# A state-space block, attention and routed experts on one core: attention and expert slots in one block, first score maxima computed in the state-space tail, odd slots' weights issued by ScalarE

## The chip, the cores and the metric

The kernel is one program on 1 core of a Trainium2 chip. The metric is device time in microseconds (us) of one execution; the median of 3 runs of the kernel before is 885.46 us (885.44 to 886.73). The trace comes from another execution, taken by the hardware profiler; differences are worked out within it.

## The reference

The input is X, 8 batches of 512 tokens with 128 features. Three parts follow one another:

```python
# 1  state space (4 heads of 64, state 64, causal convolution of 4 taps)
z, xBC, dt = split(X @ W_in.T);  xBC = silu(conv(xBC) + conv_b);  dt = softplus(dt + dt_bias)
h = h * exp(-dt * exp(A_log)) + dt * B * x;  y = C . h + D * x
x1 = layernorm(2 * X + rms_norm(y * silu(z)) @ W_out.T)
# 2  attention, 16 heads of 8, over the 512 tokens of a batch
x2 = x1 + softmax(q k^T / sqrt(8)) v @ w_proj
# 3  each token goes to one of 8 experts (argmax of its logits), 128 -> 512 -> 128
xn = layernorm(x2);  e = argmax(xn @ gate_w + gate_b)
out = layernorm(x1 + x2 + gelu(xn @ w1[e]) @ w2[e])
```

(The last line stands for the residuals and the norms around the expert part; the constant parts are folded into weights by the kernel.)

## The kernel before, in words

Three functions run one after the other, each in a block of its own. At the end of a block every engine drains and all meet at a barrier.

**mamba_phase** (0 to 280 us) takes the 8 batches as a software pipeline. For each engine a call of `batches` lists stages in the order in which that engine issues them, each with a lag of 0, 1 or 2 batches. In the last two steps there is no new batch: only stages with lag 1 or 2 remain, for batches 6 and 7. On PE these are `outputs` (L383, L387), `project_out` (L397), the sums of squares (L401), `turn` (L409: transposes of the normalised rows) and `project_qkv` (L416: values, L423: q and k). VectorE (DVE) has the gate (L610), the norm and the split of q and k into bf16 parts (`rests` L644, `other_parts` L650). ScalarE (ACT) has `normed` (L468), `affine` (L491) and `kept` (L500). SP stores q, k and v to DRAM (L280), and ends by waiting until all has landed. Ahead of the batches there is a set-up: SP issues constants (L238), DVE scales taps and weights (L514, L517), and a chain of small steps (L526 to L544 on DVE, L435 to L441 on ACT) makes the decays, for which PE waits (L307) before its first convolution (L313).

**attention_phase** (280 to 762 us) takes 8 batches in 4 groups of 4 heads. For a group, PE computes the scores first for their row maxima (`scores`, L938: two tiles of 128x512 at a time in one of two banks, `s_ps`); DVE takes each pair's negated maxima (`maxima`, L1140); POOL splits them into three bf16 parts (`split_max`, L1308 to L1314); PE turns them into rows (`max_rows`, L966); ACT copies the rows (L1093); SP puts them into 12 extra rows of `q_st` by a DMA (L871), against which `k_st` has rows of ones for the head's own three (`own_row`). Then `scores_t` (L947) gives the transposed scores with the maximum already subtracted, ACT takes the exponential (L1081) and PE multiplies with the values (L958). The maxima run two groups ahead. So before the first `scores_t` the block computes 16 pairs of score tiles with their maxima, and loads q and k (L860, L862), `own_head` (L885), `own_row` (cast by DVE, L1132; written by L890) and its constants (L896, L899). Later parts give each token's logits, its expert and its place, and POOL scatters rows of 128x257 (the normalised row, the token's number and the residual) to a region of scratch per expert (L1341). At the end POOL waits until the scatters have landed; then the block ends.

**expert_phase** (771 to 887 us) takes 40 slots of 128 rows of one expert, eight buffers deep. `pipeline` lists stages with lags in slots. SP loads a slot's rows (L1460) and its first weights `w_k` (L1467), one after the other (the first two weights are loaded by ACT, L1520). PE has `turn` (L1478), `up` a slot later (L1486, 8 matmuls with L1496's form) and `down` two later (L1496); ACT `affine` (L1508) and `gelu` (L1515); DVE makes the scatter's index (`put`, L1531 and L1534, lag 4), adds the residual and takes mean and variance (L1543 to L1550, lag 3) and normalises (`norm`, L1557, lag 5); POOL takes the root for two slots at once (`rsqrt`, L1572, lag 4) and scatters each slot to the output (L1579, lag 5).

Of the kernel before, what the change touches and what calls it, by code (L numbers as in the profile page):

```python
# [5 lines left out]
F32 = mybir.dt.float32  # L6
# [26 lines left out]
EPS = 1e-5  # L33


def mamba_phase(nc, sem, d, keep):

    with ExitStack() as ctx:
# [15 lines left out]
        conv_row = sb("conv_row", [P, KC, Q * P])  # L54
# [10 lines left out]
        zeros = sb("zeros", [P, P])  # L65


        NC = B * MH * J
        dt_bias = sb("dt_bias", [P, MH])
        a_log = sb("a_log", [P, MH])  # L70
        a_pos = sb("a_pos", [P, MH])
        dt_raw = sb("dt_raw", [P, NC])
        dt_abs = sb("dt_abs", [P, NC])
        dt_exp = sb("dt_exp", [P, NC])
        dt_ln = sb("dt_ln", [P, NC])
        dt_um1 = sb("dt_um1", [P, NC])
        dt_isz = sb("dt_isz", [P, NC])
        dt_lnz = sb("dt_lnz", [P, NC])
        dt_div = sb("dt_div", [P, NC])
        dt_rec = sb("dt_rec", [P, NC])  # L80
        dt_num = sb("dt_num", [P, NC])
        dt_l1p = sb("dt_l1p", [P, NC])
        dt_tok = sb("dt_tok", [P, B, MH + 1, J])
        dt_a = sb("dt_a", [P, NC])
        decay_tok = sb("decay_tok", [P, NC])
        decay_row = sb("decay_row", [P, P])
        decay_cut = sb("decay_cut", [P, P])
        decay_cum = sb("decay_cum", [P, P])
# [10 lines left out]
        seg = sb("seg", [P, MH, T])  # L99
# [5 lines left out]
        y_gate = sb("y_gate", [P, 2, Q, T])  # L105
        y_sq = sb("y_sq", [P, Q, T])
# [24 lines left out]
        xt_in = [sem(f"xt_in{b}") for b in range(B)]  # L131
# [53 lines left out]

        passed_dve = keep["passed"]["dve"]
        passed_sp = keep["passed"]["sp"]

        N_CONST = 0
        N_SET = 3 + Q + KC + 2  # L190

        def batches(eng, *stages):

            def step(b, r, p):
                for lag, stage in stages:
                    q = (p - lag) % 2
# [22 lines left out]
        def _(sp):  # L219
# [3 lines left out]
                (conv_row[:].rearrange("p k c -> p (k c)"), d["conv_row"].partition_broadcast(P)),  # L223
# [7 lines left out]
                (ident[:], d["ident"]),  # L231
            ] + [(d_skip[HD * (h % 2):HD * (h % 2) + HD, h // 2:h // 2 + 1], d["D"][h:h + 1].partition_broadcast(HD))
# [57 lines left out]
            batches(sp, (1, load_x), (0, load_decays), (0, move_c), (2, store))  # L290
# [4 lines left out]
        def _(pe):  # L295
# [14 lines left out]
            def conv_tile(b, n, tile):  # L310
# [4 lines left out]
                mm.then_inc(in_proj, 1)  # L315

# [53 lines left out]
            def outputs(b, r, p):  # L370

                for q in range(Q):
# [7 lines left out]
                    for c in range(J):  # L380
                        for k in range(2):
# [10 lines left out]
            def project_out(b, r, p):  # L392

                pe.wait_ge(gate_done, Q * (b + 1))
                for j in range(J):
                    for q in range(Q):
                        mm = pe.matmul(bank_y[0][:, j * D:(j + 1) * D], y_gate[:, p, q, j * P:(j + 1) * P], w_outn[:, q],  # L397
                                       start=(q == 0), stop=(q == Q - 1))
                pe.wait_ge(sq_sum, b + 1)
# [12 lines left out]
            def project_qkv(b, r, p):  # L412
# [5 lines left out]
                mm.then_inc(v_mm, 1)  # L418
                pe.wait_ge(z_done, 2 * up_to(b + 3))
                for n in range(2):  # L420
                    if n == 1:
                        pe.wait_ge(conv_silu, 3 * up_to(b + 3))
# [3 lines left out]
            batches(pe, (0, project_x), (0, project_z), (1, states), (0, project_bc), (2, turn), (1, outputs),  # L426
                    (2, project_qkv), (0, turn_x), (1, project_out), (0, chunks))

        @block.scalar
        def _(act):  # L430
# [62 lines left out]
            def first_parts(b, r, p):  # L493
# [4 lines left out]
                for n in range(2):  # L498
# [3 lines left out]
            batches(act, (0, take_x), (0, take_z), (2, normed), (0, first_tap), (2, affine), (0, take_bc), (2, kept),  # L502
                    (2, first_parts), (1, squares), (2, second_parts))

        @block.vector
        def _(v):
# [139 lines left out]
            def other_parts(b, r, p):  # L646

                for n in range(2):
# [3 lines left out]
            batches(v, (0, taps), (1, gate), (0, weigh), (2, rests), (0, scans01), (1, mean_square), (0, scan2), (0, scan3),  # L652
                    (1, add_x), (0, weigh_seg), (2, other_parts), (0, carry))

        @block.gpsimd
        def _(pool):
            pool.memset(neg_half[:], -0.5).then_inc(set_pool, 1)
            pool.wait_ge(set_pool, 1)
# [35 lines left out]
            batches(pool, (2, root_ms), (1, to_chunk_end), (2, root_var), (1, add_squares), (0, carry_c))  # L694


def attention_phase(nc, sem, d, keep):
# [4 lines left out]
    with ExitStack() as ctx:  # L702
# [19 lines left out]
        zero16 = sb("zero16", [P, J * HG])  # L722
        q_st = sb("q_st", [P, 2, AH, T], BF16)
        k_st = sb("k_st", [P, 2, AH, T], BF16)
        own_head = sb("own_head", [HG * NP, HG])
        own_row = sb("own_row", [HG * NP, HG, T], BF16)
        v_tok = sb("v_tok2", [P, 2, T])
        v_st = sb("v_st", [P, 2, J, AH, 32])
        neg_max = sb("neg_max", [P, 2, J, HG])
        max_rest = sb("max_rest", [P, 2, 2, J, HG])  # L730
        max_part = sb("max_part", [P, 2, J, HG, NP], BF16)
        max_row = sb("max_row", [HG * NP, 2, T], BF16)
# [48 lines left out]
        end_done = sem("end_done")  # L781
# [5 lines left out]
        qk_in = [sem(f"qk_in{g}") for g in range(NG)]  # L787
        own_in = sem("own_in")
        own_set = sem("own_set")
        v_in = [sem(f"v_in{p}") for p in range(2)]  # L790
        v_spread = sem("v_spread")
        row_in = [sem(f"row_in{p}") for p in range(2)]
        s_mm = sem("s_mm")
        s_max = sem("s_max")
        mx_parts = sem("mx_parts")
        mx_tr = sem("mx_tr")
        mx_row = sem("mx_row")
# [31 lines left out]

        def batches(eng, body):  # L830
# [20 lines left out]
        def _(sp):  # L851
# [4 lines left out]
            def load(b, p, g):  # L856

                cols = slice(HG * g * T, HG * (g + 1) * T)
                for n in range(NP):
                    sp.dma_start(q_st[R * n:R * n + R, p].rearrange("p i t -> p (i t)")[:, cols],  # L860
                                 q_d[bass.ds(b, 1), DK * n:DK * n + R, cols].rearrange("o r c -> (o r) c")).then_inc(qk_in[g], 16)
                    sp.dma_start(k_st[R * n:R * n + R, p].rearrange("p i t -> p (i t)")[:, cols],  # L862
# [6 lines left out]
            def rows(b, g, p):  # L869
                sp.wait_ge(mx_row, NG * b + g + 1)  # L870
                sp.dma_start(q_st[KS:KM, p, HG * g:HG * g + HG],  # L871
# [6 lines left out]
            def clear_ends():  # L878

                sp.wait_ge(end_done, 1)  # L880
# [4 lines left out]
            sp.dma_start(own_head[:], d["own_head"]).then_inc(own_in, 16)  # L885
            load(0, 0, 0)
            load_v(0, 0)
            sp.wait_ge(set_dve, 1)
            for p in range(2):
                sp.dma_start(k_st[KS:KM, p].rearrange("p (g i) t -> p g (i t)", g=NG),  # L890
                             own_row[:].rearrange("p i t -> p (i t)").unsqueeze(1).broadcast_to([HG * NP, NG, HG * T])
                             ).then_inc(own_set, 16)
            for g in range(1, NG):
                load(0, 0, g)
            for to, of in consts:
                sp.dma_start(to, of).then_inc(const_in, 16)  # L896
            rows(0, 0, 0)
            for to, of in route_consts:
                sp.dma_start(to, of).then_inc(route_in, 16)  # L899
            sp.wait_ge(set_pool, 1)  # L900

            def body(b, p, r, first, last):
                for g in range(NG):
                    if g < NG - 1:
                        rows(b, g + 1, p)
                    elif not last:
                        rows(b + 1, 0, 1 - p)
                    if not last:
# [11 lines left out]
                    if last and g == 1:  # L920
                        clear(slice(E * REG, E * REG + E * P), E, RC)
# [3 lines left out]
            sp.wait_ge(w_exp_in, 16)  # L925
            sp.wait_ge(zero_in, 16 * (1 + E))

        @block.tensor
        def _(pe):
            def scores(b, g, i, u, p, r):  # L930

                n = 2 * HG * NG * b + 2 * HG * g + 2 * i + u
# [750 lines left out]
```

## Time and profile before

| what | before |
|---|---|
| median of 3 runs | 885.46 us (885.44 to 886.73) |
| the profiled execution's own time | 889.11 us |
| its span in the trace | 887.3 us |
| granted TensorE clock, mean over the span | 0.91 |
| PE / DVE / ACT / POOL busy, share of the span | 87% / 68% / 54% / 25% |

The profiled execution stands 3.65 us above the median; its span is 1.8 us shorter than its own time. The shares are averages over three parts with different limits: PE is busy nearly all the time inside the batches of parts 1 and 2, and idle in the two passages between the parts. So the passages, the last part and the chains in them are read each for itself: the stretches by windows, then each engine's instructions in order of time. In a row of the timeline the number in brackets is the idle time ahead of the instruction and what ended it; "xN" rows hold N instructions of one form, from the first one's start.

### The profile page before, as it was taken

The numbers are of one execution on the slowest core, as the hardware profiler recorded it, in microseconds if no ns is written. First come the engines' busy times: TensorE is split into PE (matmuls) and PEld (weight loads), VectorE is DVE, ScalarE is ACT, GpSimd is POOL, SyncE is SP. The second block draws the span as 40 slices with busy tenths as digits, with TensorE's granted clock in tenths as the row PEclk, the third lists the DMA queues.
The fourth block names the chain that finished last, engine by engine and source line by source line (L and its number), as shares of the span: only waits on it lengthen the run. The fifth ranks groups of instructions, "written<-read, shape, count | busy, mean of one in ns | idle before, by whom it ended". The sixth has DMA issues, their size and how long they took to land. (4 is left out here: it accounts for less than half of the span.)

```text
span 887.3 us, 16416 instructions
## 1 busy us (share of the span) xinstructions
PE 773.9 (87%) x4489; PEld 383.9 (43%) x4490; DVE 603.8 (68%) x1200; ACT 474.7 (54%) x859; POOL 223.3 (25%) x330
## 2 busy tenths in 40 slices
PE   6799999999563899999999999999999984099993
PEld 6345555555441123333333333333333322098882
DVE  1366887788833877888877888878888823146663
ACT  2222344444322177777776777777877872054441
POOL 0014433334421101112203022031220302125554
PEclk9887999999765599999999999999999996589997
DMA  5332154443314521122221221222211600466661
GB/s 160 121 81 66 61 155 154 136 118 122 101 68 107 102 71 46 43 71 56 69 59 54 69 71 51 58 58 64 82 48 51 170 4 24 111 182 187 191 189 44
DMA packets 52565, 81.52 MB, mean 92 GB/s; under 512 B 10560, under 2 KB 32448, under 8 KB 51488
## 3 DMA queue, kind: packets, MB, share of 16 engines
q1 hardware_dynamic: 48832, 73.04, 29.7%
q0 software_dynamic: 2816, 6.84, 2.3%
q10 hardware_dynamic: 864, 1.05, 0.4%
q8 instruction: 19, 0.31, 0.1%
q14 instruction: 34, 0.28, 0.1%
HBM read 57.28 MB, written 19.55 MB: 87 GB/s over the span
## 5 line engine op out<-in xcount | busy, mean ns | idle before, releaser
L1140 DVE TENSOR_REDUCE neg_max<-s_ps 128x2 f32<-128x1024 f32 x256 | 307.2, 1223 | 72.7 <-PE s_ps L938 67.3
L1081 ACT ACTIVATE p_t<-t_ps 128x512 f32<-128x512 f32 x512 | 294.6, 595 | 101.4 <-PE t_ps L947 84.4
L947 PE MATMUL t_ps<-q_st,k_st 84*128 84x512 bf16 x512 | 197.6, 388 | 7.0 <-ACT p_t L1081 5.0
L938 PE MATMUL s_ps<-k_st,q_st 72*128 72x512 bf16 x512 | 161.5, 399 | 15.5 <-DMA k_st<-scratch_k 12.3
L958 PE MATMUL pv_ps<-p_t,v_st 128*32 128x512 f32 x1024 | 139.0, 615 | 1.3 <-ACT p_t L1081 1.0
L947 PEld LDWEIGHTS t_ps<-q_st,k_st 84*128 84x128 bf16 x512 | 50.0, 99 | 173.4 <-ACT p_t L1081 137.8
L1308 POOL TENSOR_TENSOR max_part<-neg_max,zero 128x16 bf16<-128x16 f32 x32 | 7.8, 242 | 328.1 <-DVE neg_max L1140 328.1
L938 PEld LDWEIGHTS s_ps<-k_st,q_st 72*128 72x128 bf16 x512 | 47.7, 100 | 60.9 <-DVE neg_max L1140 19.4
L313 PE MATMUL bank_a<-xt,w_tap 128*128 (+4 forms) x128 | 62.1, 642 | 0.0
L448 ACT ACTIVATE x_conv<-bank_a,conv_b 128x512 f32<-128x512 f32 x16 | 11.0, 687 | 76.9 <-PE bank_a L313 76.9
L1579 POOL DMA_INDIRECT out<-fin,put x40 | 39.9, 996 | 41.8 <-DVE put L1534 40.1
L1508 ACT ACTIVATE x_t<-xt_ps,ln_b,ln_w 128x128 f32<-128x128 f32 x40 | 18.3, 458 | 54.8 <-PE xt_ps L1478 54.8
L564 DVE TENSOR_TENSOR_SCAN seg<-decay_bc,ident 128x512 f32<-128x512 f32 x32 | 46.5, 1500 | 0.0
L1486 PE MATMUL h_ps<-x_t,w_k 128*128 128x128 f32 x320 | 46.1, 289 | 0.0
L1496 PE MATMUL y_ps<-w_all,h_t 128*128 x320 | 45.9, 287 | 0.0
L1341 POOL DMA_INDIRECT scratch_rows<-row_cur,dest x32 | 31.7, 992 | 43.5 <-issue 43.5
L958 PEld LDWEIGHTS pv_ps<-p_t,v_st 128*32 128x32 f32 x1024 | 20.6, 108 | 50.4 <-issue 48.1
L1486 PEld LDWEIGHTS h_ps<-x_t,w_k 128*128 128x128 f32 x320 | 40.5, 198 | 1.4 <-issue 0.6
L1496 PEld LDWEIGHTS y_ps<-w_all,h_t 128*128 128x128 f32 x320 | 39.6, 194 | 1.8 <-issue 0.5
L313 PEld LDWEIGHTS bank_a<-xt,w_tap 128*128 128x128 f32 x128 | 25.9, 208 | 31.0 <-issue 30.4
L680 POOL TENSOR_TENSOR y_sq<-y_sq 128x512 f32<-128x512 f32 x8 | 10.1, 1266 | 112.3 <-ACT y_sq L486 112.3
L667 POOL TENSOR_TENSOR c_cum<-c_two,cum_bc 128x512 f32<-128x512 f32 x16 | 27.3, 1726 | 42.7 <-DMA c_two<-bc_conv 42.7
(180 smaller groups left out, 1003.2 us busy)
## 6 DMA issues: line engine op xcount, KB each, us to landing
w_k<-in_w SPq DMA_DIRECT2D x38, 256.0 KB, 2.8
q_st<-scratch_q SPq DMA_DIRECT2D x96, 96.0 KB
k_st<-scratch_k SPq DMA_DIRECT2D x96, 96.0 KB
decay_bc<-scratch_decay SPq DMA_DIRECT2D x8, 1024.0 KB, 5.9
rows<-scratch_rows SPq DMA_DIRECT2D x40, 128.5 KB, 2.5
scratch_q<-part SPq DMA_DIRECT2D x40, 128.0 KB, 1.7
cum_bc<-scratch_cum SPq DMA_DIRECT2D x16, 256.0 KB, 6.9
scratch_k<-part SPq DMA_DIRECT2D x24, 128.0 KB, 1.7
```

The costliest lines, as they stand in the source:

```text
L313: mm = pe.matmul(bank_a[n % 2][:, late:T], w_tap[:, k, tile * P:(tile + 1) * P], xt[:, bass.ds(b * T, T - late)], start=(late == 0), stop= ...
L564: v.tensor_tensor_scan(seg[:, h], decay_bc[:, p, h], ident[:], 0.0, ALU.mult, ALU.add).then_inc(seg_scan, 1)
L667: pool.tensor_tensor(c_cum[:, q], c_two[:, p], cum_bc[:, p, q], ALU.mult).then_inc(c_cum_done, 1)
L938: mm = pe.matmul(s_ps[u][:, j % 2], q_st[0:KS, p, HG * g + i, j * P:(j + 1) * P], k_st[0:KS, p, HG * g + i], start=True, stop=True)
L947: pe.matmul(t_ps[i % 2][:], k_st[0:KM, p, HG * g + i, m * P:(m + 1) * P], q_st[0:KM, p, HG * g + i], start=True, stop=True).then_inc(st_mm, 1)
L958: mm = pe.matmul(pv_ps[32 * i:32 * i + 32, :], v_st[:, p, m, HG * g + i], p_t[:, (HG * m + i) % NPT], start=(m == 0), stop=(m == J - 1), t ...
L1081: act.activation(p_t[:, (HG * m + i) % NPT], t_ps[i % 2][:], ACT.Exp, scale=SCALE).then_inc(exp_done, 1)
L1140: v.tensor_reduce(neg_max[:, g % 2, 2 * u:2 * u + 2, i], s_ps[u][:], AX_X, ALU.max, negate=True).then_inc(s_max, 1)
L1341: pool.indirect_dma_start(d["rows"], bass.IndirectOffsetOnAxis(dest[:, j:j + 1], 0), row_cur[:, j], None).then_inc(rows_out, 16)
L1486: mm = pe.matmul(h_ps[u % 2][:, c * P:(c + 1) * P], w1_k[u % W][:, c * P:(c + 1) * P], x_t[u % 2][:], start=True, stop=True)
L1496: mm = pe.matmul(y_ps[u % 2][:, 0:D], h_t[u % 2][:, c * P:(c + 1) * P], w2[:, bass.ds(e, 1), c].rearrange("p o n -> p (o n)"), start=(c == ...
L1579: pool.indirect_dma_start(out, bass.IndirectOffsetOnAxis(put_u[u][:], 0), fin[u][:], None).then_inc(fin_out[u], 16)
```

## The change

1. **Early maxima.** 24 score tiles of batch 0 (12 of the first 16 pairs) are computed in the last two steps of mamba_phase, one tile at a time in two of its banks: `early_scores` on PE (L355), `early_maxima` on DVE (L741), then for group 0 the split on POOL, the rows on PE (L372), the copy on ACT and the DMA on SP. ACT loads q and k of groups 0 and 1 at the start of the last but one step (12 DMAs, `early_load`); SP writes `own_row` to three `k_st` tiles and loads group 2 (9 DMAs). `own_head` becomes one more constant of mamba_phase, and its cast to `own_row` (12x2048) stands on DVE between L517's and L526's steps. Attention begins with the 4 pairs that are left; its constants are issued behind the first rows.
2. **One block.** The expert part (`expert_slots`) follows in attention's block. POOL doesn't wait for its scatters there; SP does (`rows_out`, `zero_in`), just before it loads the first rows. The first eight slots' weights are loaded ahead of that, even ones by SP and odd ones by ACT, into `k_st`'s tiles; rows go to `q_st`'s tiles, and banks of attention are reused.
3. **Slots.** From slot 8 on, odd slots' first weights are issued by ACT, between `affine` and `gelu`; SP issues two rows and one weight for each pair. POOL's scatter comes two slots behind `rsqrt` in its order; DVE's `norm` comes 3 steps behind `add` (2 before), and `put` in the step of `add`.

Core of the diff:

```diff
+            def early_scores(first, last):
+                for s in range(first, last):
+                    g, i, j = s // 16, s // 4 % 4, s % 4
...
+                    else:
+                        pe.wait_ge(early_max, s - 1)
+                    pe.matmul((bank_g, bank_h)[s % 2][:], q_st[g][0:KS, i, j * P:(j + 1) * P], k_st[g][0:KS, i],
+                              start=True, stop=True).then_inc(early_mm, 1)
...
-            batches(pe, (0, project_x), (0, project_z), (1, states), (0, project_bc), (2, turn), (1, outputs),
-                    (2, project_qkv), (0, turn_x), (1, project_out), (0, chunks))
+            batches(pe, (0, project_x), (0, project_z), (1, states), (0, project_bc), ("end", beside_turn), (2, turn),
+                    ("end", behind_turn), (1, outputs), (2, project_qkv), ("end", behind_qkv), (0, turn_x), (1, project_out),
+                    ("end", behind_out), (0, chunks))
...
+            def early_loads(n):
+                if n == 0:
+                    act.wait_ge(qk_out, (KR + NP) * 16 * (B - 3))
+                    for g in range(2):
+                        early_load(act, g)
...
                 v.tensor_scalar(w_outn[:, q], w_out[:, q], norm_w[:, q:q + 1], 0.5, ALU.mult, ALU.mult).then_inc(set_dve, 1)
+            v.tensor_copy(own_row[:], own_head[:].unsqueeze(2).broadcast_to([HG * NP, HG, T])).then_inc(set_dve, 1)
...
+            def early_maxima(first, last):
+                for s in range(first, last):
+                    g, i, j = s // 16, s // 4 % 4, s % 4
+                    v.wait_ge(early_mm, s + 1)
+                    v.tensor_reduce(neg_max[:, g, j:j + 1, i], (bank_g, bank_h)[s % 2][:], AX_X, ALU.max, negate=True
+                                    ).then_inc(early_max, 1)
...
-            for g in range(2):
-                for i in range(HG):
-                    if g == 1 and i == 2:
-                        max_rows(0, 0)
-                    for u in range(2):
-                        scores(0, g, i, u, 0, 0)
-            pe.wait_ge(const_in, N_CONST)
-            pe.wait_ge(own_set, 16 * 2)
+            for n in range(EARLY, 4 * HG):
+                scores(0, n // (2 * HG), n // 2 % HG, n % 2, 0, 0)
+            pe.wait_ge(own_set, 16 * 3)
...
-            pool.wait_ge(rows_out, 16 * J * B)
...
+        sp.wait_ge(counted, 11)
+        for k in range(0, U, 2):
+            load_w1(k)
+        sp.wait_ge(counted, 12)
+        sp.wait_ge(zero_in, 16 * (1 + E))
+        sp.wait_ge(rows_out, 16 * J * B)
+        for k in range(NSLOT):
...
+            sp.dma_start(rows[k % U], d["rows"][bass.ds(row, P)]).then_inc(rows_in[k % U], 16)
+            if k >= U and k % 2 == 0:
+                load_w1(k)
...
-            pipeline(v, (4, index), (3, add), (5, norm))
+        pipeline(v, (3, no_row), (3, add), (3, put), (3, stats), (6, norm), (3, spread), (3, variance))
...
-            pipeline(pool, (4, rsqrt), (5, scatter))
+        pipeline(pool, (0, rsqrt), (2, scatter))
```

PE in the last step of mamba_phase (batch 7), now: `early_scores` are the L355 rows, L477 is `turn`, L484 and L495 are `project_qkv`.

```order
L355 MATMUL bank_h<-k_st0_0,q_st0_0 128x512 [waits early_max]
L477 MATMUL bank_t1<-ident4,x1_n 128x128 [waits xb_done,n1_done]
L477 MATMUL bank_t1<-ident4,x1_n 128x128 x3
L355 MATMUL bank_g<-k_st0_0,q_st0_0 128x512 [waits early_max]
L355 MATMUL bank_h<-k_st0_0,q_st0_0 128x512 [waits early_max]
L355 MATMUL bank_g<-k_st0_1,q_st0_1 128x512 [waits early_max,qk_in1]
L484 MATMUL bank_t0<-w_qkv,xln_t 128x128 [waits xln_done]
L484 MATMUL bank_t0<-w_qkv,xln_t 128x128 x3
L355 MATMUL bank_h<-k_st0_1,q_st0_1 128x512 [waits early_max]
L355 MATMUL bank_g<-k_st0_1,q_st0_1 128x512 [waits early_max]
L495 MATMUL bank_a1<-xln_t,w_qkv 128x512 [waits z_done]
L355 MATMUL bank_h<-k_st0_1,q_st0_1 128x512 [waits early_max]
```

Before, L409, L416 and L423 follow one another there; now six score tiles stand between the turn and the last product of `project_qkv`, each behind a wait for a maximum of DVE.

PE at the start of attention, now: the four pairs that are left (`s_ps`), then the first `scores_t`.

```order
L1050 MATMUL s_ps0<-k_st0_1,q_st0_1 128x512 x2
L1050 MATMUL s_ps1<-k_st0_1,q_st0_1 128x512 x2
L1050 MATMUL s_ps0<-k_st0_1,q_st0_1 128x512 [waits s_max]
L1050 MATMUL s_ps0<-k_st0_1,q_st0_1 128x512
L1050 MATMUL s_ps1<-k_st0_1,q_st0_1 128x512 [waits s_max]
L1050 MATMUL s_ps1<-k_st0_1,q_st0_1 128x512
L1059 MATMUL t_ps0<-q_st0_0,k_st0_0 128x512 [waits row_in0,own_set]
```

Before, 16 such pairs stand ahead of the first `scores_t`; twelve of them have moved into mamba_phase.

SP in the expert slots, now (k_st0_0 and k_st0_1 hold first weights, the q_st0 tiles rows):

```order
L1579 DMA q_st0_0<-scratch_rows 128x257
L1560 TENSOR_LOAD expert
L1560 ISA x2
L1564 ISA [waits up_mm]
L1564 DMA k_st0_0<-in_w1 128x512
L1573 TENSOR_LOAD slot_row
L1573 ISA x2
L1579 ISA [waits x3_done,put_done]
L1579 DMA q_st0_0<-scratch_rows 128x257
```

Before, SP alternates a slot's rows (L1460) and its weights (L1467); now a weight comes with every second slot's rows.

## Rows read from the trace of the kernel before

**Rows 1.** Windows: engines' busy time (count), granted clock, DMA share, GB/s.

```profile
core 0: us, PE busy (x) PEld busy (x) DVE busy (x) ACT busy (x) POOL busy (x), PEclk, DMA share, GB/s
232.00:280.00 48.00, 23.47 (x124) 15.10 (x124) 21.28 (x59) 14.64 (x30) 9.69 (x9) 0.61 0.19 67
280.00:310.00 30.00, 20.56 (x48) 3.74 (x48) 22.73 (x21) 3.87 (x6) 5.56 (x17) 0.50 0.57 110
690.00:700.00 10.00, 10.00 (x68) 4.48 (x64) 8.01 (x12) 7.76 (x15) 3.19 (x7) 1.00 0.86 251
800.00:850.00 50.00, 47.12 (x347) 41.94 (x346) 30.27 (x144) 21.51 (x41) 28.88 (x32) 1.00 0.66 189
```

**Rows 2.** Timeline, set-up of mamba_phase: SP, DVE and PE.

```profile
10.66 0.44 SPq L238 DMA_DIRECT2D ident<-in_ident  x1
...
17.05 0.48 DVE L517 TENSOR_SCALAR w_outn<-w_out,norm_w 128x128 f32<-128x128 f32 x2
18.39 0.29 DVE L526 TENSOR_TENSOR dt_raw<-bank_g,dt_bias 128x128 f32<-128x128 f32 x1 [0.87 <-PE bank_g L302]
...
24.18 0.45 PE L307 MATMUL bank_h<-ident,decay_tok 128*128 128x128 f32 x1 [5.83 <-ACT decay_tok L441]
```

**Rows 3.** Timeline, PE in the last two steps of mamba_phase.

```profile
267.32 1.11 PE L409 MATMUL bank_t<-ident,x_n 128*128 128x128 f32 x4 [8.22 <-ACT x_n L468]
269.30 2.08 PE L416 MATMUL bank_t<-w_qkv,xln_t 128*128 128x128 f32 x8 [0.87 <-ACT xln_t L491]
271.17 3.02 PE L423 MATMUL bank_a<-xln_t,w_qkv 128*128 128x512 f32 x4
```

**Rows 4.** Timeline, start of attention: SP, DVE and PE.

```profile
279.99 0.40 SPq L885 DMA_DIRECT2D own_head<-in_own_head  x1
...
281.40 2.95 DVE L1132 CAST own_row<-own_head 12x2048 bf16<-12x2048 f32 x1 [4.49 <-DMA own_head<-in_own_head]
...
286.15 1.89 PE L938 MATMUL s_ps<-k_st,q_st 72*128 72x512 bf16 x4 [11.97 <-DMA k_st<-scratch_k]
...
287.31 14.28 DVE L1140 TENSOR_REDUCE neg_max<-s_ps 128x2 f32<-128x1024 f32 x12 [2.63 <-PE s_ps L938]
...
305.09 0.63 PE L947 MATMUL t_ps<-q_st,k_st 84*128 84x512 bf16 x1
...
309.57 0.59 PE L966 MATMUL misc<-ident_bf,max_part 128*12 128x128 bf16 x4
```

**Rows 5.** Line L702 (attention's block ends), then timeline, SP's first slots.

```profile
L702 POOLq DRAIN  x1: 2691/2691/2691, 768.4 to 768.4; - x1
...
772.12 2.98 SPq L1460 DMA_DIRECT2D rows<-scratch_rows  x3
```

**Rows 6.** Timeline, slots while PE waits for nothing, then in the steady state.

```profile
784.17 1.06 PE L1486 MATMUL h_ps<-x_t,w_k 128*128 128x128 f32 x8
...
786.07 1.06 PE L1486 MATMUL h_ps<-x_t,w_k 128*128 128x128 f32 x8
...
820.26 0.34 SPq L1460 DMA_DIRECT2D rows<-scratch_rows  x1
...
822.40 1.03 POOL L1579 DMA_INDIRECT out<-fin,put  x1 [1.30 <-DVE put L1534]
...
822.65 0.34 SPq L1460 DMA_DIRECT2D rows<-scratch_rows  x1
822.97 0.33 PE L1478 MATMUL xt_ps<-ident,rows 128*128 128x128 f32 x1 [0.30 <-DMA rows<-scratch_rows]
```

**Rows 7.** Line L1467 (weights issued by SP): issue to landing.

```profile
DMA to landing us min/median/max: 2.5/2.8/3.3
```

**Rows 8.** Timeline, end of the slots: PE's last products, POOL's last scatter.

```profile
869.04 1.06 PE L1486 MATMUL h_ps<-x_t,w_k 128*128 128x128 f32 x8
...
869.93 2.20 PE L1496 MATMUL y_ps<-w_all,h_t 128*128 x16
...
881.25 0.96 POOL L1579 DMA_INDIRECT out<-fin,put  x1 [0.30 <-issue]
```

More of the change, by code:

```diff
@@ L64, in mamba_phase @@
         neg_half = sb("neg_half", [P, 2 * J])
-        zeros = sb("zeros", [P, P])
         NC = B * MH * J
+        seg = sb("seg", [P, MH, T])
+        set_up = seg[:].rearrange("p h (n c) -> p (h n) c", c=NC)
+        (dt_raw, dt_abs, dt_exp, dt_ln, dt_um1, dt_isz, dt_lnz, dt_div, dt_rec, dt_num, dt_l1p, dt_a,
+         decay_tok, decay_row, decay_cum, zeros) = (set_up[:, n] for n in range(16))
         dt_bias = sb("dt_bias", [P, MH])
@@ L130, in mamba_phase @@
         const_in = sem("const_in")
-        xt_in = [sem(f"xt_in{b}") for b in range(B)]
+        xt_in = keep["load_in"]
         w_in_in = sem("w_in_in")
@@ L195, in step @@
                 for lag, stage in stages:
+                    if lag == "end":
+                        if isinstance(b, int) and b >= B:
+                            stage(b - B)
+                        continue
                     q = (p - lag) % 2
@@ L828, in attention_phase @@
         N_ROUTE = 16 * len(route_consts)
+        slots = expert_slots(sem, sb, d, keep, out, q_st[0], k_st[0], s_ps, t_ps, neg_half, rows_out, zero_in)
         def batches(eng, body):
@@ L878, in clear_ends @@
             def clear_ends():
-                sp.wait_ge(end_done, 1)
+                sp.wait_ge(counted, 1)
                 for e in range(0, E, 2):
@@ L883, in clear_ends @@
                     clear(bass.ds(row, P), 1, RC)
-            sp.dma_start(own_head[:], d["own_head"]).then_inc(own_in, 16)
-            load(0, 0, 0)
             load_v(0, 0)
[L888 to L900, printed above, removed]
+            load(0, 0, 3)
             def body(b, p, r, first, last):
@@ L907, in body @@
                         rows(b + 1, 0, 1 - p)
+                    if first and g == 0:
+                        for at in [k_st[0][3]] + k_st[1]:
+                            sp.dma_start(at[KS:KM].rearrange("p i t -> p (i t)"), own_row[:].rearrange("p i t -> p (i t)")
+                                         ).then_inc(own_set, 16)
+                        for to, of in consts:
+                            sp.dma_start(to, of).then_inc(const_in, 16)
+                    if first and g == 1:
+                        for to, of in route_consts:
+                            sp.dma_start(to, of).then_inc(route_in, 16)
                     if not last:
@@ L924, in _ @@
             clear_ends()
[L925 to L926 removed]
+            slots["sp"](sp)
         @block.tensor
@@ L1020, in body @@
                     to = ahead(b, g, last)
+                    if first and g == NG - 1:
+                        pe.wait_ge(const_in, N_CONST)
+                        pe.wait_ge(own_set, 16 * 2 * NG)
                     for m in range(J):
@@ L1069, in _ @@
             rank_rows(B - 1)
+            pe.wait_ge(s_max, 2 * HG * NG * B - EARLY)
+            pe.wait_ge(exp_done, HG * J * NG * B)
+            pe.wait_ge(w_exp_in, 16)
+            slots["pe"](pe)
         @block.scalar
@@ L1122, in _ @@
             n2_copy(B - 1)
-            act.wait_ge(end_done, 1)
+            act.activation(warm[:], ident[:, 0:1], ACT.Gelu_apprx_tanh).then_inc(warmed, 1)
+            act.wait_ge(counted, 1)
             for e in range(1, E, 2):
@@ L1248, in _ @@
-            v.wait_ge(route_in, N_ROUTE)
+            for i in range(EARLY // 2 - HG, HG):
+                maxima(0, 1, i)
             def body(b, p, r, first, last):
@@ L1352, in body @@
                         second_norm(b - 1)
+                    if first and g == NG - 1:
+                        pool.wait_ge(route_in, N_ROUTE)
                     to = ahead(b, g, last)
```

609 lines of the change are left out of this document (345 added, 264 removed).

## The prediction

> **What bounds the kernel now.** I read the stretches first [rows 1]. They show that the two passages between the parts and the slots are what this change can reach. In 232 to 280 (the last two steps of the state space) PE is busy 23.5 of 48 us at a mean granted clock of 0.61; in 280 to 310 (attention's first maxima) it is busy, but at 0.50, the lower of its two levels (1.2 GHz). In the steady state of the slots PE is busy 47.1 of 50. That looks like a PE bound; the timeline says otherwise, and I read it next, passage by passage.
>
> At attention's start [rows 4] the chain is DVE's: twelve maxima back to back in 14.28 us, 1.19 each. From the block's first instruction (279.99) to the second group's rows on PE (309.57) pass 29.6 us, in which no exponential can run until near the end.
>
> In the slots [rows 6] PE's products follow one another every 1.90 us (784.17, 786.07) while the first loaded slots last. From 784.17 to the last slot's `up` at 869.04 [rows 8] there are 36 slots, so 2.36 each. What the steady state waits for is the rows' DMA, and behind it SP: rows are issued at 820.26 and 822.65, 2.39 apart, with one weight issue between, and PE's turn at 822.97 waits 0.30 for rows. A transfer lands 2.8 us after its issue [rows 7] and SP waits for none, so SP's two issues per slot, 1.2 us each, set the pitch. POOL's scatters wait 1.30 for DVE's index and norm as well.
>
> **The change, part by part.** Sums are made against the profiled execution, and the difference is carried over to the median; the profiled execution took 889.11, 3.65 more than the median of 885.46.
>
> *Set-up, +2.5.* The cast of `own_row` (2.95) [rows 4] now stands on DVE ahead of `dt_raw`, and one more constant of 0.44 ahead of both [rows 2]. L517 ends at 17.05 + 0.48 = 17.53; with 0.44 + 2.95 that is 20.92, against 18.39 for `dt_raw` now. The whole chain behind it ends in PE's wait of 5.83 us at 24.18, so nothing covers it. Bounds: 0 (the steps behind could absorb it) and 3.4 (no slack before 18.39).
>
> *Tail of the state space, +4.2.* A score tile costs PE 1.89 / 4 = 0.47 at the lower clock [rows 4]; a single tile's maximum costs DVE half a pair's, 0.6. Of 24 tiles most lie in PE's idle time, 24.5 us of the 48 [rows 1], the 8.22 us ahead of the turn above all [rows 3]. In the chain I count: tiles 2 to 5 inside `outputs`, 4 x 0.47 = 1.9; tiles 14 to 16, 1.4 in an idle 0.87 behind the turn, +0.5; 17 and 18 ahead of q and k, +0.9; 19 between them, +0.5. That is 3.8, and 0.4 is my estimate for waits for a maximum. Bounds: 0 (all in idle time), and 24 x 0.6 = 14.4 (each tile waits for the maximum two before it and nothing covers that). The 12 loads that ACT issues and the 9 of SP stand ahead of stages that wait for their input there; they are counted at nothing, and as part of the upper bound if that cover is missing.
>
> *Start of attention, -20.3.* Four pairs are left. Two pairs take PE 1.89; the fourth waits for two maxima, 0.95 + 2 x 1.19 = 3.3, and takes 0.95, so with 0.5 for a block's first instruction (estimate) the first `scores_t` comes at 4.8. From there to the second group's rows took 309.57 - 305.09 = 4.5, so 9.3 in place of 29.6. The loads of q and k lie in the passage before, and the constants go behind the first rows, where SP has nothing urgent. Bounds: -14.3 (only the twelve maxima) and -24.8 (the first `scores_t` directly followed).
>
> *Between attention and slots, -2.7.* POOL's drain of 2.69 us starts at 768.4 [rows 5], when the rows have landed; SP's first rows come at 772.12. Without a block's end SP can issue at about 768.4, and the first weights have landed by then. I take the drain alone; bounds 0 and -3.7.
>
> *Slots, -14.4.* SP now issues three transfers per two slots, 3 x 1.2 = 3.6, or 1.8 a slot, under PE's 1.90. ScalarE, busy 21.5 of 50 us [rows 1] or 1.03 per slot at 2.39, gets 0.6 more (an issue like SP's, every other slot); POOL has 28.9 of 50, or 1.38, and its 1.30 wait goes with the scatter a pair late; DVE has 1.45. So PE is next, at 1.90: 36 x 1.90 = 68.4 against 869.04 - 784.17 = 84.87, 16.5 less, of which I give back 2.0 for the loop's ends (chosen). The traffic rises from 189 to 189 x 2.39 / 1.90 = 238 GB/s; 690 to 700 carried 251 at a share of 0.86 [rows 1], so it is possible with little room. Bounds: 0 and -16.5.
> The trace puts the bound on SP's issue, and this is where a rule speaks against the change: the Trainium skill, page "DMA: Bandwidth & Descriptors", section "Issuing engines are not separate DMA queues", says that transfers started by different engines run on the same 16 DMA engines and interleave, and that several issuers save only the issue time, "which is usually small relative to the DMA itself". By that this term would be 0 and the sum 866; the rows show issue time as all of the pitch, so I keep -14.4.
>
> *End of the slots, -3.0.* PE ends at 869.93 + 2.20 = 872.13, the last scatter at 882.21 [rows 8], 10.1 later: POOL is two pairs behind. Without its waits about one root (0.7), some 2 us of DVE's steps and three scatters of 0.96 + 0.30 are left, near 7. Bounds 0 and -4.
>
> Sum: 2.5 + 4.2 - 20.3 - 2.7 - 14.4 - 3.0 = -33.7, so 885.46 - 33.7 = 851.8, and I say 852.
>
> **Rivals.**
> - *Transfers bind the slots.* With issue split, rows and weights land later instead, and the pitch stays at 2.39. For it: 238 GB/s is near the 251 that was carried at 0.86. Against: landing at 2.8 us with a share of 0.66 shows no queue yet. Time: 852 + 14.4 = 866.
> - *PE stays near 2.2 a slot,* because a wait for an odd weight (issued by ScalarE in its order, late) opens gaps between its products. 36 x 0.2 to 0.3 back: 860.
> - *The tail gives back.* Tiles wait for DVE's maxima one after another and the last two steps stretch by the upper bound: 14.4 - 4.2 = 10 more, 862.
> - *Slower: ScalarE's weight issue couples the slots.* It waits for `up` of the slot eight before and stands between `affine` and `gelu`; if `affine`, `up`, `gelu` and `down` (0.5 + 1.1 + 0.6 + 1.1) and the issue (0.6 a slot) with their handovers come to be serial, a slot takes about 4.2: 852 + 36 x 2.3 = 935. It decides from 1.90 + 33.7 / 36 = 2.84 a slot. Against: two slots are in flight on every buffer, as in the kernel before.
> - *It doesn't do what it says:* the block's end moves nothing since rows must land anyhow: 855, inside the range and counted with the forecast.
>
> **How the numbers follow.** The forecast 0.62, bound transfers 0.10, PE at 2.2 0.12, the tail 0.10, coupled slots 0.03, something else that gives all back 0.03. The forecast's own bounds, not all at one end, make 845 to 858; the range reaches down by the terms' lower ends and up past 866: 842 to 868. A measurement here tells 0.2% (1.8 us) from no change. Faster 0.95, same 0.02, slower 0.03.
>
> **What would show it.** In the changed profile the first convolution of the state space starts 2.5 later; attention's block starts near 287 (both additions) and its first `scores_t` comes within 5 us of that; no drain lies between the last scatter of rows and the slots' first rows; PE's `up` rows in the slots are 1.90 apart with no idle ahead of the turn, SP's rows come in pairs 3.6 to 3.8 apart; POOL's scatter follows its root without 1.30 of idle; four scatters or fewer stand behind PE's last product, ending within 7 us. I would be wrong if PE still waits for rows or weights at 2.2 or more a slot, if the maxima in the tail push the block's end past 290, or if attention's first exponentials still wait for its maxima for 20 us.

## The result, and the profile after

The changed kernel took 853.46 us (median of 4 runs, 851.35 to 854.76) against 886.10 of the kernel before (885.44 to 888.21): a ratio of 0.9625 [0.9599, 0.9652], 32.6 us less. The forecast was 852 (842 to 868). The profiled execution of after took 853.0 with a span of 851.2, so its span is 36.1 us below that of before; the profiled execution of before stood 3.0 us above the median, that of after 0.5 below, which is the rest.

The 36.1 us by passages, each the distance between two rows of the trace of its kernel:

| passage | before | after | difference | forecast |
|---|---|---|---|---|
| to PE's first convolution | 24.42 | 24.75 | +0.3 | +2.5 |
| from there to attention's first instruction | 255.57 | 259.59 | +4.0 | +4.2 |
| from there to the second group's rows on PE | 29.58 | 7.89 | -21.7 | -20.3 |
| from there to the end of the last scatter of rows | 453.3 | 452.8 | -0.5 | 0 |
| from there to SP's first rows of a slot | 9.25 | 8.02 | -1.2 | -2.7 |
| from there to `up` of slot 3 | 12.05 | 11.09 | -1.0 | 0 |
| `up` of slot 3 to `up` of slot 39 | 84.87 | 68.23 | -16.6 | -14.4 |
| from there to the end of the last scatter | 13.17 | 11.12 | -2.1 | -3.0 |
| from there to the end of the span | 5.1 | 7.7 | +2.6 | 0 |

The set-up in the timeline of after, DVE and PE; it answers to [rows 2] and to the cast in [rows 4]:

```profile
17.21 0.47 DVE L601 TENSOR_SCALAR w_outn<-w_out,norm_w 128x128 f32<-128x128 f32 x2
17.60 1.21 DVE L602 CAST own_row<-own_head 12x2048 bf16<-12x2048 f32 x1
18.73 0.27 DVE L611 TENSOR_TENSOR seg<-bank_g,dt_bias 128x128 f32<-128x128 f32 x1
...
24.75 7.44 PE L339 MATMUL bank_a<-xt,w_tap 128*128 128x512 f32 x14
```

The cast takes 1.21 here, 2.95 at attention's start before, and the slack of 0.87 ahead of `dt_raw` took up most of it. DVE's chain there begins 0.16 later with one more constant (17.21 against 17.05). The end of the state space and the start of attention in the timeline of after (PE, then SP, DVE and PE); they answer to [rows 3] and [rows 4]:

```profile
270.24 1.11 PE L477 MATMUL bank_t<-ident,x_n 128*128 128x128 f32 x4 [0.24 <-ACT x_n L541]
271.14 0.63 PE L355 MATMUL bank_g<-k_st,q_st 72*128 72x512 bf16 x1
271.57 0.63 PE L355 MATMUL bank_h<-k_st,q_st 72*128 72x512 bf16 x1
272.65 0.58 PE L355 MATMUL bank_g<-k_st,q_st 72*128 72x512 bf16 x1 [0.45 <-DVE neg_max L741]
273.04 1.91 PE L484 MATMUL bank_t<-w_qkv,xln_t 128*128 128x128 f32 x8
...
284.34 0.34 SPq L983 DMA_DIRECT2D v_tok<-scratch_v  x1
...
285.43 6.00 DVE L1254 TENSOR_REDUCE neg_max<-s_ps 128x2 f32<-128x1024 f32 x5 [2.17 <-PE s_ps L1050]
...
288.67 0.63 PE L1059 MATMUL t_ps<-q_st,k_st 84*128 84x512 bf16 x1
...
292.23 0.59 PE L1078 MATMUL misc<-ident_bf,max_part 128*12 128x128 bf16 x4
```

From the turn to the values (L477 to L484) pass 2.80 us in place of 1.98: three score tiles stand there, the third behind a maximum of DVE. From the block's first instruction to the first `scores_t` it is 4.3 us; four maxima and one of the next group stand in a row on DVE where sixteen did.

The slots in the timeline of after (POOL, SP, PE, POOL); they answer to [rows 5], [rows 6] and [rows 8]:

```profile
744.05 0.96 POOL L1453 DMA_INDIRECT scratch_rows<-row_cur,dest  x1 [0.30 <-issue]
...
753.03 10.25 SPq L1579 DMA_DIRECT2D q_st<-scratch_rows  x9
...
764.12 1.06 PE L1599 MATMUL s_ps<-x_t,k_st 128*128 128x128 f32 x8
...
832.35 1.06 PE L1599 MATMUL s_ps<-x_t,k_st 128*128 128x128 f32 x8
...
842.51 0.96 POOL L1707 DMA_INDIRECT out<-fin,put  x1 [0.31 <-DMA out<-fin,put]
```

The waits of after between the two `up` rows:

```profile
engine line waited for: us in total, times, longest us
ACT h_t L1636 <- PE s_ps L1599: 22.8, 36, 1.2
...
DVE x L1666 <- PE t_ps L1609: 16.8, 33, 0.7
POOL out L1707 <- DVE fin L1689: 14.8, 13, 3.6
```

A window of after, with the columns of [rows 1]:

```profile
770.00:820.00 50.00, 50.00 (x450) 50.00 (x449) 35.55 (x186) 27.30 (x53) 35.88 (x40) 1.00 0.77 238
```

The line of the block's end in after (duration in ns, start in us):

```profile
L825 POOLq DRAIN  x1: 5952/5952/5952, 845.0 to 845.0; - x1
```

ScalarE and VectorE wait for PE now, and PE for nobody: 50.00 of 50 busy, `up` every 1.895 us (68.23 / 36); this distance from slot to slot is called the pitch below. The traffic is 238 GB/s at a share of 0.77. The drain at the end, 5.95 us, is the row that the prediction had no term for.

### The profile page after: what moved, and what is told of

Same layout as the page of the kernel before. It is cut to its first block, busy times and chain, and to the rows that moved or that the text cites. A ratio compares the mean times of both kernels' runs of the same rounds, so it can differ in the third digit from the quotient of the medians.

```text
span 851.2 us, 16435 instructions
## 1 busy us (share of the span) xinstructions
PE 757.1 (89%) x4489; PEld 378.7 (44%) x4490; DVE 597.2 (70%) x1212; ACT 474.3 (56%) x862; POOL 220.8 (26%) x329
## 4 chain that ended last, share of the span: by engine, by line
PE 56%; DVE 4%; issue 2%; DMA 2%; ACT 1%; POOL 1%; POOLq 0%; SPq 0%; ACTq 0%; DVEq 0%
PE pv_ps L1070 14%; PE t_ps L1059 14%; PE s_ps L1050 12%; PE s_ps L1599 4%; PE t_ps L1609 4%; DVE neg_max L1254 2%; PE misc L1086 2%; PE misc L1098 1%; DMA scratch_rows<-row_cur,dest 1%; PE misc L1078 1%; PE misc L1110 1%; ACT p_t L1195 1%; PE s_ps L1591 1%; PE misc L1092 0%; PE misc L1104 0%
## 5 line engine op out<-in xcount | busy, mean ns | idle before, releaser
L1254 DVE TENSOR_REDUCE neg_max<-s_ps 128x2 f32<-128x1024 f32 x244 | 293.1, 1222 | 70.8 <-PE s_ps L1050 68.2
L1050 PE MATMUL s_ps<-k_st,q_st 72*128 72x512 bf16 x488 | 149.4, 388 | 3.3 <-PEq L39 1.9
L1599 PE MATMUL s_ps<-x_t,k_st 128*128 128x128 f32 x320 | 44.1, 283 | 0.4 <-ACT x_t L1629 0.4
L1609 PE MATMUL t_ps<-w_all,h_t 128*128 x320 | 42.3, 276 | 0.0
L1599 PEld LDWEIGHTS s_ps<-x_t,k_st 128*128 128x128 f32 x320 | 40.5, 199 | 0.6 <-issue 0.6
L1636 ACT ACTIVATE h_t<-s_ps 128x512 f32<-128x512 f32 x40 | 23.9, 597 | 27.2 <-PE s_ps L1599 27.2
L1609 PEld LDWEIGHTS t_ps<-w_all,h_t 128*128 128x128 f32 x320 | 39.0, 192 | 0.1
L1629 ACT ACTIVATE x_t<-s_ps,ln_b,ln_w 128x128 f32<-128x128 f32 x40 | 18.2, 458 | 31.2 <-PE s_ps L1591 30.9
```

The lines of the kernel that those rows point to most:

```text
L1050: mm = pe.matmul(s_ps[u][:, j % 2], q_st[p][g][0:KS, i, j * P:(j + 1) * P], k_st[p][g][0:KS, i], start=True, stop=True)
L1254: v.tensor_reduce(neg_max[:, g % 2, 2 * u:2 * u + 2, i], s_ps[u][:], AX_X, ALU.max, negate=True).then_inc(s_max, 1)
L1599: mm = pe.matmul(h_ps[u % 2][:, c * P:(c + 1) * P], w1_k[u][:, c * P:(c + 1) * P], x_t[u % 2][:], start=True, stop=True)
L1609: mm = pe.matmul(y_ps[u % 2][:, 0:D], h_t[u % 2][:, c * P:(c + 1) * P], w2[:, bass.ds(e, 1), c].rearrange("p o n -> p (o n)"), start=(c == ...
L1636: act.activation(h_t[u % 2][:], h_ps[u % 2][:], ACT.Gelu_apprx_tanh).then_inc(gelu_done, 1)
```

## The experiments

Each edit is made to the changed kernel. On the chips of these runs single executions spread more than in the first measurement (the kernel before from 881.7 to 895.2 us), so a ratio is known to half a per cent, and stages are compared within traces. The changed kernel run again beside three of them gave 858.57 against 890.03, a ratio of 0.9622 [0.9568, 0.9676].

> The changed kernel again, beside the three that follow, so that their stages are compared on one chip. About 853 (or as much above it as this chip's kernel before is above 886).

**SP issues all first weights.**

```diff
-            if k >= U and k % 2 == 0:
+            if k >= U:
                 load_w1(k)
-        pipeline(act, (2, affine), (0, load_w1), (3, gelu))
+        pipeline(act, (2, affine), (3, gelu))
```

> SP issues odd slots' first weights too, as before the change; everything else as changed. Theory (SP's issue set the slots' pitch): two issues of 1.2 us per slot, so PE's up products come 2.35 to 2.4 apart in place of 1.90, 31 loop slots later by 14 to 16 us, about 868. Rival (the scatter a pair late freed the slots, transfers and issue were beside it): pitch stays 1.90, 853 to 854. Second rival (ScalarE's issue costs its own chain): pitch below 1.90, faster than 853.

Measured: 863.51, a ratio of 0.9725 [0.9659, 0.9792]; the 36 slots took 79.62 us (from 760.97 to 840.59), 11.4 more than in after. SP in the timeline of this run:

```profile
815.28 0.33 SPq L1564 DMA_DIRECT2D k_st<-in_w  x1
816.50 0.33 SPq L1579 DMA_DIRECT2D q_st<-scratch_rows  x1
817.64 0.33 SPq L1564 DMA_DIRECT2D k_st<-in_w  x1
```

Its waits from 761 to 841:

```profile
PEld s_ps L1591 <- DMA q_st<-scratch_rows: 4.1, 9, 1.1
PE s_ps L1591 <- DMA q_st<-scratch_rows: 3.1, 7, 0.9
```

SP issues back to back, 2.36 us per slot, and PE waits for rows again. The mean over the 36 slots is lower (2.21) because the eight weights loaded early give SP a lead that the first slots use up. Over the last 19 slots it is 2.36 too. So SP's issue bounds the slots when ScalarE doesn't take a part of it.

**The order of root, norm and scatter goes back.**

```diff
-        pipeline(v, (3, no_row), (3, add), (3, put), (3, stats), (6, norm), (3, spread), (3, variance))
+        pipeline(v, (4, no_row), (4, put), (3, add), (3, stats), (3, spread), (3, variance), (5, norm))
-        pipeline(pool, (0, rsqrt), (2, scatter))
+        pipeline(pool, (4, rsqrt), (5, scatter))
```

> The order of POOL's root and scatter and of DVE's norm and index goes back (root and scatter one slot apart, norm two steps behind add); ScalarE still issues odd weights. Theory (two bounds of nearly one size stood in the slots: SP's issue at 2.39 and a ring root, norm, next slot's add to variance, second norm, scatter, root of 0.77 + 1.70 + 0.35 + 0.9 + 0.96 = 4.68 us per pair): pitch goes back to about 2.34, about 868. Rival (the ring only followed SP): pitch stays at 1.90 to 2.0, 853 to 857.

Measured: 878.09, 0.9866 [0.9811, 0.9921]; the 36 slots took 85.14 us (767.30 to 852.44), 16.9 more than in after. POOL in the timeline of this run, with DVE's second norm:

```profile
814.47 0.72 POOL L1700 TENSOR_TENSOR rstdc<-var_ec,neg_half 128x2 f32<-128x2 f32 x1
816.50 1.03 POOL L1707 DMA_INDIRECT out<-fin,put  x1 [1.30 <-DVE put L1658]
817.29 0.34 DVE L1689 TENSOR_SCALAR fin<-x,mvc,rstdc 128x128 f32<-128x128 f32 x1
818.54 0.96 POOL L1707 DMA_INDIRECT out<-fin,put  x1 [1.01 <-DVE put L1658]
819.52 0.72 POOL L1700 TENSOR_TENSOR rstdc<-var_ec,neg_half 128x2 f32<-128x2 f32 x1
```

Its waits from 767 to 853, the last line from SP's own:

```profile
DVE fin L1689 <- POOL rstdc L1700: 19.3, 16, 1.3
...
PE t_ps L1609 <- DVE x L1666: 11.7, 14, 0.9
...
SPq L1578 <- DVE put L1658: 20.6, 16, 1.6
```

From root to root pass 5.05 us, 2.5 per slot (2.52 over the last 19), while SP waits for others and no engine waits for rows or weights. This is a ring, steps that each wait for the one before, and the first again for the last: DVE's norm waits for the root, the scatter for the norm, the next root stands behind the scatter, and in the end PE waits for DVE. (The profile puts the scatter's wait down to `put`, whose end lies nearest; but the scatter's own `put` is a step older, and it starts 0.91 us behind the end of its norm, 817.63 to 818.54.) The ring is longer than the 4.68 that was expected: from norm to second norm pass 2.06 (815.23 to 817.29) in place of 1.70. The root's, norm's and index's places were moved together, so the run doesn't tell which of them matters most.

So a second bound of its own stands in the slots when this order is kept, of nearly the same size as SP's issue. Going back on SP's issue alone loses 11.4 of the 16.6 us that the slots gained. Going back on the order alone loses all of them: 85.14 us against 84.87 before, so with the old order ScalarE's issue buys nothing. The way from the last `up` to the end of the span is longer too in this run, 24.1 us against 18.9, since POOL is further behind; that adds to a loss that was forecast at 868 us in all.

**A drain of POOL ahead of the slots; then one in the slots as well.**

```diff
             scatter(B - 1)
+            pool.drain()
             slots["pool"](pool)
...
             pool.indirect_dma_start(out, bass.IndirectOffsetOnAxis(put_u[u][:], 0), fin[u][:], None).then_inc(fin_out[u], 16)
+            if u == 5:
+                pool.drain()
```

The first run has only the first edit.

> An explicit drain of POOL between attention's last scatter of rows and the slots, where POOL is idle. Theory (a drain costs POOL 0.083 us for each indirect DMA that it has issued since the last one: 2.69 us for 32 and 3.33 for 40 before, 5.95 for 72 after): the drain at the end falls from 5.95 to 3.3 and the kernel gains 2.6 us, about 850.8. Rival (the end's drain depends on the block's length or its last scatters, not on the count since a drain): it stays near 5.95, 853.5.

> The early drain, and one more behind every eighth scatter of the slots (slots 5, 13, 21, 29, 37). Theory (0.083 us per indirect DMA since the last drain, and POOL has idle time in the slots, 35.9 of 50 us busy): each costs 0.5 to 0.7 us beside PE's work, pitch stays 1.90, the end's drain falls to 0.2 to 0.5 us, about 848. Rival (a drain holds up the scatters behind it): end short all the same, but slots 3 us longer, 851. If the cost hangs on something else: 853.

Measured: 853.10, 0.9593 [0.9540, 0.9645], and 858.22, 0.9651 [0.9596, 0.9706]. The last drain of the kernel before, of the run with the early drain, and of the run with six (line views; ns):

```profile
L1371 POOLq DRAIN  x1: 3327/3327/3327, 883.8 to 883.8; - x1
```

```profile
L1481 POOLq DRAIN  x1: 13358/13358/13358, 744.5 to 744.5; - x1
...
L825 POOLq DRAIN  x1: 3320/3320/3320, 849.1 to 849.1; - x1
```

```profile
L1710 POOLq DRAIN  x5: 3753/4143/5191, 781.7 to 846.9; - x5
...
L825 POOLq DRAIN  x1: 212/212/212, 855.9 to 855.9; - x1
```

The count theory holds at the end: 2.69 us for 32 scatters [rows 5], 3.33 and 3.32 for 40, 5.95 for 72, 0.21 for the last two. The early drain takes 2.6 us off the end. Its own 13.36 us begin while the last scatters are still running (the last ends at 748.27) and end at 757.9, 11.6 us before POOL's next work. In the median the gain is not shown: the interval overlaps that of the changed kernel. The theory failed in the slots: a drain's row there is 3.8 to 5.2 us long, not 0.7 (the first begins 1.3 us before the end of the scatter ahead of it), the 36 slots took 71.25 us in place of 68.2 to 69.1 in the traces with undrained slots, and the one behind slot 37 stood on the path (16.3 us from PE's last `up` to the last scatter's end, 11.1 in after). That a drain beside transfers under way also waits for these would explain both long rows, the early one as well (32 scatters that had landed cost 2.69), but it was not measured by itself.

**Four weights early in place of eight.** Slots 4 to 7 get theirs in turn, even ones from SP, odd ones from ScalarE.

```diff
-        for k in range(0, U, 2):
+        for k in range(0, 4, 2):
             load_w1(k)
...
-            if k >= U and k % 2 == 0:
+            if k >= 4 and k % 2 == 0:
                 load_w1(k)
...
-        for k in range(1, U, 2):
+        for k in range(1, 4, 2):
```

> Only four slots' first weights (0 to 3) are loaded ahead of the rows; 4 to 7 go in their slots' turn, even ones by SP behind the rows, odd ones by ScalarE. Theory (the eight early loads, 2 MB, share the DMA engines with POOL's last scatters of rows: these landed 5.4 us after their end before, 7.2 to 8 now): first rows come 1.5 to 2 us sooner after the last scatter, kernel 1.5 to 2 us less than the changed one. Rival (the scatters land when they do, and the weights left for later hold up the first slots): first rows as in the changed kernel, first slots longer by 1 to 2 us.

Measured: 854.91, 0.9605 [0.9555, 0.9656], not told apart from the changed kernel beside it. In the traces of one chip, SP's first rows came 8.5 us after the last scatter's end (745.97 to 754.45). With eight early weights it was 9.6 in the changed kernel run again (749.94 to 759.52), but 8.5 and 8.4 in two other runs of that chip (751.73 + 0.96 to 761.16 with sixteen early tiles, 741.65 + 0.96 to 751.01 in the first run with memsets). So an earlier issue of the rows is not shown. What differs is the way to `up` of slot 3: it comes 18.7 us after the last scatter's end with four weights, 19.7 to 20.2 in those three runs, and on the chip of the last experiments 18.2 and 18.3 against 19.3 twice. So the early weights do hold up the slots, by about a microsecond. The eight slots behind slot 3 take 15.2 us in all four runs of the first chip, so the rival's loss is not seen; the gain is too small for the medians.

**Sixteen early tiles in place of 24** (one constant, and the two loops' ends cut to it).

```diff
-N_EARLY = 24
+N_EARLY = 16
```

> 16 early score tiles in place of 24 (group 0 alone); attention begins with 8 pairs. Theory (in the tail a tile costs little, at attention's start a pair costs DVE's 1.19): the block before ends about 2 us sooner, the first transposed scores come 4.8 us later behind it, the kernel 2.5 to 3 us more than the changed one. Rival (each tile in the tail costs its 0.6 of DVE): tail 4.8 shorter, sum unchanged.

Measured: 859.25, 0.9639 [0.9589, 0.9688]. Against the changed kernel on the same chip, from the turn of batch 7 to attention's start pass 2.5 us less (273.41 to 285.72, 273.79 to 288.57), and from there to the first `scores_t` 4.7 us more (9.0 against 4.3). The traces agree with the theory; the medians (0.7 us apart) can't tell.

**A cast beside POOL's memsets.** In the first of two runs POOL was released one step of DVE too late, and its memset began 0.1 us behind the cast's end. The diff is the second run's.

```diff
+            pool.wait_ge(set_dve, 7)
+            for n in range(2):
+                pool.memset(c_cum[:], 0.0).then_inc(set_pool, 1)
+                pool.wait_ge(set_pool, 3 + n)
             pool.wait_ge(set_dve, N_SET)
```

> In the set-up POOL writes zeros twice over a tile of 128x1024 (that it writes itself later) while DVE casts own_row. Theory (the cast took 2.95 at attention's start before because POOL's two memsets of 128x1472 ran beside it, and 1.21 in the set-up because POOL was idle there): the cast takes 2.5 to 3 and the first convolution starts 1.3 to 1.8 us later. Rival (the place or the clock made the difference): it stays near 1.21 and nothing moves.

> As the earlier run with POOL's memsets in the set-up, but POOL is released three steps of DVE sooner, so that the first memset runs when the cast begins (there it came 0.1 us behind the cast). Theory (DVE's cast between two SBUF tiles can't run beside POOL's memset): the cast takes 2 to 3 in place of 1.21, the first convolution starts 0.8 to 1.8 us later than 24.8. Rival: the cast stays at 1.21.

DVE and POOL in the timeline of the second run:

```profile
17.01 1.25 DVE L601 TENSOR_SCALAR w_outn<-w_out,norm_w 128x128 f32<-128x128 f32 x2
17.41 1.92 DVE L602 CAST own_row<-own_head 12x2048 bf16<-12x2048 f32 x1
...
17.11 3.11 POOL L771 MEMSET c_cum<- 128x1024 f32 x2 [16.22 <-DVE ident_bf L599]
```

The cast took 1.92 in place of 1.21, the two scalings ahead of it 1.25 in place of 0.47, the two memsets 3.11 in place of 1.96 (the first run, undisturbed by the cast), and the first convolution came at 25.25: 9.72 us after DVE's first scaling of the taps, 9.03 in after, so 0.7 us later. The missed first run showed the same elsewhere: a 128x128 scaling on DVE took 0.97 beside the memset, 0.23 otherwise. So the direction is shown and the size is below what was expected; how much of the 2.95 before is due to its memsets of 128x1472 stays open. The Trainium skill, page "SBUF — State Buffer", section "Who interferes with whom", says that one pair of ports is shared by VectorE and GpSimd as an exclusive lock, and that casts and scalar operations in a two-port mode can block on it; the trace agrees (1.21 against 1.92).

**PE kept busy.** Matmuls on constants fill two idle stretches of PE; their results are overwritten.

```diff
+            def fill(to, count):
+                for _ in range(count):
+                    pe.matmul(to[:], ident[:, 0:P], ident[:], start=True, stop=True)
+
+            def ahead_of_states(n):
+                if n == 0:
+                    pe.wait_ge(state_done, 5 * (B - 1))
+                    fill(bank_h, 5)
...
-                    early_scores(9, 14)
+                    early_scores(9, 11)
+                    pe.wait_ge(ms_done, B)
+                    fill(bank_y[1], 3)
+                    early_scores(11, 14)
```

> Eight matmuls of 128x512 fp32 on constants, whose results are overwritten, fill two idle stretches of PE in the last two steps of the state space (five behind the last chunks, three between early tiles 10 and 11). Theory (the granted clock falls to its lower level after PE has been idle there, 231 to 237 in the trace, and the products behind run at half speed): with the first stretch filled the outputs from 243 on take 7 to 9 us in place of 10.7, and attention begins 3 to 5 us sooner, 849 to 851. Rival (the clock falls all the same, or the fill delays the products behind it): no gain, or up to 3 us loss.

Measured: 853.84, 0.9639 [0.9588, 0.9691]: no gain. Windows of after, then of this run, with the row of PE's wait between them:

```profile
231.00:238.00 7.00, 1.52 (x15) 1.26 (x14) 6.77 (x22) 0.00 (x0) 3.36 (x2) 0.58 0.77 203
...
245.00:255.00 10.00, 10.00 (x59) 5.00 (x59) 3.55 (x6) 0.14 (x1) 0.00 (x0) 0.50 0.27 70
```

```profile
231.00:238.00 7.00, 6.94 (x32) 4.06 (x30) 6.97 (x10) 1.08 (x2) 4.08 (x4) 1.00 0.60 172
...
242.62 0.58 PE L355 MATMUL bank_g<-k_st,q_st 72*128 72x512 bf16 x1 [2.81 <-DVE seg L681]
...
245.00:255.00 10.00, 9.92 (x57) 4.22 (x57) 4.68 (x7) 2.28 (x5) 0.00 (x0) 0.53 0.41 107
```

The granted clock stayed at 1.00 (2.4 GHz) while the fill ran, 0.58 without it, but was at its lower level again in the outputs behind: between the fill and them PE still waits for DVE, 2.81 us in one piece. The outputs gained under a microsecond (9.38 us in place of 10.16).

**Put together:** the early drain with four weights, and with PE's fill as well.

> The early drain of POOL and four weights early together. Theory: the end's drain 3.3 in place of 5.95, first rows about a microsecond sooner; 3 to 3.5 us less than the changed kernel, a ratio to the kernel before of 0.958. Rival (the early drain and the row scatters' landing exclude each other's gain): 0.9595 or more.

> The early drain, four weights early and PE's filled stretches together. Theory: the gains add, 6 to 8 us less than the changed kernel, a ratio of 0.953 to 0.956. Rival (no gain from the fill): 0.958.

Measured: 852.63, 0.9601 [0.9559, 0.9643], and 850.59, 0.9588 [0.9548, 0.9629]. Both intervals overlap that of the changed kernel, so no version is shown to beat it, and the 0.953 to 0.956 expected of all three did not come. In the traces, from the end of the last scatter of rows to the end of the span pass 103.2 and 103.1 us, where after took 106.2 (745.01 to 851.2) and two other traces of the same chip 106.4 and 106.5. So the drain and the four weights are worth about 3 us there, as forecast.

## Why the prediction was right, and where a step was not

The time was right, 853.5 for 852, and the two large terms carry it: attention's start (-21.7 for -20.3) and the slots (-16.6 for -14.4; the 2.0 given back for the loop's ends was not needed). The tail of the state space came as summed, +4.0 for +4.2, and its parts fit: the outputs with tiles 2 to 5 took 10.16 us in place of 8.33 (+1.8 for +1.9), and from the last turn to attention's start came +1.4 for +1.9. Four steps missed. Set-up, start and end of the slots and the drain come to +2.8 over their terms (-2.2, +1.5, +0.9, +2.6); the two large terms came out 3.6 lower than forecast, two passages counted at nothing 1.5 lower, and the trace's sum is -36.1 for -33.7. That the median stands within 2 us of the forecast is in part luck: the misses have both signs, and the profiled execution of before stood above its median.

- *Set-up, +0.3 for +2.5.* The step took the cast's 2.95 from a place where POOL's memsets ran beside it. Alone it takes 1.21. The constant was put at 0.44, and the chain began 0.16 later.
- *Between attention and slots, -1.2 for -2.7, and +2.6 at the very end, for which there was no term.* "I take the drain alone" failed: the drain is a price per scatter issued since the last drain, and joining the blocks only moved it to the end (2.69 + 3.33 before, 5.95 after). The rows also came later behind their scatters: before, POOL's wait for them was over 5.5 us after the last scatter's end (762.87 to 768.4), in after SP issued 8.0 us after it, so leaving out the drain and the block's start gained 1.2. The early weights' transfers are part of this, by about a microsecond at `up` of slot 3; the rest stays open.
- *"SP's two issues per slot set the pitch"* is half of it. The run with SP's issues alone put back gives 2.36 per slot, the run with the old order of root, norm and scatter alone 2.5: two bounds of nearly one size, of which I named the second as a wait only. The sum was right since the change removes both; with ScalarE's issue but the old order the step would have forecast most of the 14.4, and the run shows nothing gained (85.14 for 84.87).
- *End of the slots, -2.1 for -3.0.* Five scatters and two roots still follow PE's last product (835.33), and they end 8.1 us behind it, not 7.

Of the rivals, the one by which the block's end moves nothing came true in its place: -1.2 and -1.0 up to slot 3, +2.6 at the end, nearly nothing in sum. That transfers bind the slots is refuted: 238 GB/s ran at a share of 0.77, PE waiting for none. The Trainium skill (page "DMA: Bandwidth & Descriptors", section "Issuing engines are not separate DMA queues") says that issuing from several engines saves only the time of the issue, usually small beside the transfer. Here that time was no small part: with the new order, 2.36 against 1.90 us per slot. ScalarE's issue between `affine` and `gelu` coupled nothing (1.895 per slot), and the tail did not stretch beyond its sum.

## What to carry to other kernels

Before crediting a change with a removed bound, look for the ring of the same period beside it: here SP's issue and a root-norm-scatter ring both stood near 2.4 us per slot. With only SP's issue relieved the 36 slots stayed at 85.1 us, with only the ring loosened they came to 79.6, with both to 68.2. A wait at a barrier is not gone with the barrier: ask what it waits for, and where that is paid next. And a duration is taken from a row only with what ran beside it.

## What was not expected of the hardware

A drain of POOL at a block's end costs 0.083 us for each indirect DMA since the last drain (2.69 / 32, 3.33 / 40, 5.95 / 72), and an explicit one in an idle passage takes that share off the end (5.95 to 3.32); among transfers under way a drain's row took 3.8 to 5.2 us for 6 to 8 of them.
